# Identity transposes in five waits of TensorE ahead of the first y product

### What does this kernel compute?

```python
def _L0_attn_ref(x, W_qkv, temp, W_out, b_out):          # x: layer-normed input
    w = (x @ W_qkv.T).reshape(B, N, h, d).transpose(0, 2, 1, 3)
    norm = jnp.sqrt(jnp.sum(w * w, axis=-2, keepdims=True))
    w_normed = w / jnp.maximum(norm, 1e-12)
    logits = jnp.sum(w_normed * w_normed, axis=-1) * temp[None, :, :]
    Pi = jax.nn.softmax(logits, axis=1)
    Pi_n = Pi / (jnp.sum(Pi, axis=-1, keepdims=True) + 1e-08)
    dots = jnp.einsum('bhn,bhnd->bhd', Pi_n, w * w)[:, :, None, :]
    attn = 1.0 / (1.0 + dots)
    out = -(w * Pi[..., None]) * attn
    out = out.transpose(0, 2, 1, 3).reshape(B, N, D)
    return out @ W_out.T + b_out

x = x + _L0_attn_ref(_layernorm(x), W_qkv, temp, W_out, b_out)
x = x + _layernorm(x) @ weight.T + pooled @ disha        # pooled: sums of the normed x over groups of 64
```

### What was edited?

TensorE transposes the identity into a bank of `acc` that holds nothing of use: 10 times ahead of `pi_to_rows(0)`, 4 times ahead of `spread_pi(0, 0)`, 12 times ahead of `logit_strips(1, 1)`, 4 times ahead of `logit_tokens(1)` and 16 times ahead of `project_y(0, 0)`. Ahead of the burst of 12 it waits until ScalarE has emptied the bank. Nothing reads these results, and the next product in the bank overwrites them.

```diff
--- before.py
+++ after.py
@@ -65,6 +65,7 @@
     FIRST, LAST = -2, B + 2
     FILL = 2
     FIRST_ACT = 2
+    BEFORE_PI, BEFORE_SPREAD, BEFORE_STRIPS, BEFORE_TOKENS, BEFORE_Y = 10, 4, 12, 4, 16
 
     with ExitStack() as ctx:
         def sb(name, shape, dt=F32):
@@ -1111,6 +1112,11 @@
                 reach(pe, own_rows_ready, b + 1)
                 nc.tensor.matmul(pi_tot, widen_any[:], own_rows[:], start=True, stop=True).then_inc(tot_done, 1)
 
+            def keep_busy(n, bank):
+
+                for k in range(n):
+                    transpose(acc[:, bank, k % HT * P:(k % HT + 1) * P], ident[:])
+
             def stage_xn(b, h, free_sem, free):
 
                 reach(pe, xn_ready, 2 * b + h + 1)
@@ -1150,15 +1156,21 @@
 
             pe.wait_ge(wt_lo, 3)
             pe.wait_ge(widen_ready, 3 + STRIPS)
+            keep_busy(BEFORE_PI, 2)
             pi_to_rows(0)
+            keep_busy(BEFORE_SPREAD, 2)
             spread_pi(0, 0)
             head_totals(0)
             project_w(1, 2)
             project_w(1, 3)
             spread_pi(0, 1)
             stage_xn(2, 0, xt_lo_ready, 4)
+            pe.wait_ge(w_saved, GROUPS + 2)
+            keep_busy(BEFORE_STRIPS, 1)
             logit_strips(1, 1)
+            keep_busy(BEFORE_TOKENS, 1)
             logit_tokens(1)
+            keep_busy(BEFORE_Y, 1)
             project_y(0, 0)
             project_y(0, 1)
             stage_xn(2, 1, xt_lo_ready, 5)
```

### What does the profiler show before the change?

The page is one execution under the profiler, slowest core; times in us unless marked ns, Lnnn a source line. Parts: engine busy times, 40 slices in busy tenths (PEclk is TensorE's granted clock), DMA queues, the critical chain, the costliest instruction groups (busy, mean ns, idle before and its releaser), DMA issues.

```text
span 411.7 us, 8236 instructions
## 1 busy us (share of the span) xinstructions
PE 392.0 (95%) x2980; PEld 357.5 (87%) x2980; DVE 337.0 (82%) x833; ACT 288.6 (70%) x633; POOL 304.5 (74%) x310
## 2 busy tenths in 40 slices
PE   8877799999999999999999999999999999998896
PEld 8655789989898999989898999989898999987785
DVE  5989598888888898888888898898888896777774
ACT  3685479695977869695977869696977869483430
POOL 2407768979697888979797888969797888764632
PEclk9998699999999999999999999999999999999899
DMA  7600020411305050411305050311405020202022
GB/s 264 224 18 1 2 102 2 157 50 77 129 2 206 2 204 2 147 60 65 140 2 206 0 206 0 142 65 51 156 2 204 2 103 2 103 2 102 2 102 103
DMA packets 6248, 35.07 MB, mean 85 GB/s; under 512 B 896, under 2 KB 1856, under 8 KB 2368
## 3 DMA queue, kind: packets, MB, share of 16 engines
q1 hardware_dynamic: 5856, 34.21, 22.2%
q10 hardware_dynamic: 352, 0.33, 0.3%
HBM read 17.76 MB, written 16.78 MB: 84 GB/s over the span
## 4 chain that ended last, share of the span: by engine, by line
PE 85%; DVE 8%; ACT 2%; issue 1%; DMA 1%; POOL 1%; DVEq 0%; ACTq 0%; SPq 0%; POOLq 0%
PE acc L1043 45%; PE acc L1032 19%; PE stage L994 12%; PE logit L1079 4%; PE spread L1105 3%; DVE ln_stats L680 2%; PE logit L994 1%; DVE xt_lo L611 1%; DMA x_tok<-in_L_attn_x_dram 1%; DVE x L792 1%; ACT w_sq L455 1%; DVE ln_stats L801 1%; DVE x1t_lo L611 1%; ACT xn L503 0%; POOL ln_rstd L357 0%
## 5 line engine op out<-in xcount | busy, mean ns | idle before, releaser
L339 POOL TENSOR_TENSOR x<-x,z_scaled 128x512 f32<-128x512 f32 x60 | 77.9, 1311 | 16.5 <-ACT z_scaled L473 16.5
L326 POOL TENSOR_TENSOR u_lo<-u_ch,u_hi 128x1024 fp32r<-128x1024 f32 x29 | 69.8, 2406 | 13.7 <-ACT u_hi L463 13.7
L331 POOL TENSOR_TENSOR x_tok<-x_tok,bias 128x2048 f32<-128x2048 f32 x16 | 73.7, 4611 | 0.0
L1043 PE MATMUL acc<-wo_hi,u_hi 128*128 128x256 f32 x256 | 55.1, 297 | 3.0 <-DVE u_lo L768 2.0
L445 ACT ACTIVATE x1t_hi<-stage 128x1024 fp32r<-128x1024 f32 x31 | 31.8, 1027 | 36.2 <-PE stage L994 36.1
L792 DVE TENSOR_TENSOR x<-x_tok,acc 128x512 f32<-128x512 f32 x64 | 42.2, 678 | 16.9 <-PE acc L1043 16.9
L1043 PE MATMUL acc<-wf_hi,x1t_hi 128*128 128x256 f32 x256 | 54.8, 296 | 0.1
L357 POOL TENSOR_TENSOR ln_rstd<-ln_var,neg_half 128x8 f32<-128x8 f32 (+1 forms) x32 | 51.5, 1610 | 2.5
L1043 PE MATMUL acc<-wo_hi,u_lo 128*128 128x256 f32 x256 | 52.4, 287 | 0.0
L1043 PE MATMUL acc<-wo_lo,u_hi 128*128 128x256 f32 x256 | 52.4, 287 | 0.0
L503 ACT ACTIVATE xn<-x_tok,ln_rstd 128x256 f32<-128x256 f32 x116 | 49.6, 508 | 3.7 <-POOL ln_rstd L357 3.6
(11 more groups left out here) (114 smaller groups left out, 903.9 us busy)
## 6 DMA issues: line engine op xcount, KB each, us to landing
x_tok<-in_L_attn_x_dram SPq DMA_DIRECT2D x15, 1024.0 KB, 5.6
out_dram<-x SPq DMA_DIRECT2D x15, 1024.0 KB, 4.2
x_tok<-in_L_attn_x_dram SPq DMA_DIRECT2D x2, 512.0 KB, 5.8
out_dram<-x SPq DMA_DIRECT2D x2, 512.0 KB, 2.6
raw_q<-in_L_attn_W_qkv_dram ACTq DMA_DIRECT2D x1, 256.0 KB, 5.5
raw_f<-in_L_ffn_weight_dram SPq DMA_DIRECT2D x1, 256.0 KB, 5.1
raw_o<-in_L_attn_W_out_dram SPq DMA_DIRECT2D x1, 256.0 KB, 5.4
bias<-in_L_attn_b_out_dram SPq DMA_DIRECT2D x1, 128.0 KB
```

The source lines that it names most:

```text
L326: nc.gpsimd.tensor_tensor(u_lo[:, c], u_ch[:, c], u_hi[:, c].bitcast(F32), ALU.subtract).then_inc(u_lo_ready, 1)
L331: nc.gpsimd.tensor_tensor(x_tok[:, slot], x_tok[:, slot], bias[:].unsqueeze(1).to_broadcast([P, TILES, D]), ALU.add).then_inc(biased, 1)
L339: nc.gpsimd.tensor_tensor(x1[:, q, pair], x1[:, q, pair], z_scaled[:, pair], ALU.add).then_inc(out_ready, 1)
L1043: ins = nc.tensor.matmul(acc[:, bank, j * D:(j + 1) * D], a[:, c, tok], w[:, c], start=(n == 0 and c == 0), stop=(n == 2 and c == CH - 1))
```

### What were the times without the change?

| | |
|---|---|
| time, median of 3 runs | 411.96 us (411.71 to 413.07) |
| the profiled execution's own time | 413.41 us |
| its span in the profile | 411.7 us |
| TensorE busy | 392.0 us, 95% of the span |
| VectorE, GpSimd, ScalarE busy | 82%, 74%, 70% |
| chain that ended last | TensorE 85%, VectorE 8% |
| mean granted clock of TensorE | 0.983 |

### What was expected?

It took the chain of softmax, u and its split, then from 43.9 us half-clock TensorE, as the bound; 2.59 + 0.37 = 2.96 us, of which 2.7 counted: 412.0 - 2.7 = 409.3 us, range 408.6 to 411.2.

### Faster or slower?

New time over old: 0.9954, so close to no change.

| | before | after |
|---|---|---|
| time, median of 9 runs each, side by side | 412.21 us (411.57 to 413.77) | 410.66 us (409.76 to 411.17) |
| the profiled execution's own time | 413.41 us | 410.94 us |
| its span | 411.7 us | 409.2 us |
| TensorE busy | 392.0 us | 393.4 us |
| mean granted clock in it | 0.983 | 0.995 |

The ratio of after to before is 0.9954, with a 95% interval of 0.9939 to 0.9969: 1.9 us faster (0.0046 x 412), 1.3 to 2.5 by the interval. The medians differ by less, 412.21 - 410.66 = 1.55 us, since the times of before fall into two groups (five of 411.57 to 412.21 us, four of 413.07 to 413.77). The forecast was 2.7 us faster.

The account below looks back on a forecast made before the run.

Parts of the forecast that it names:

- the bursts are free while they fit: Five waits of TensorE: at full clock bursts of 1.1, 0.4, 1.3, 0.4 and 1.7 us fit and add nothing to the path.
- the dip from 33 to 36 us: Earlier half-clock stretch: removing it gives nothing, since ScalarE waits there for GpSimd's rstd until 35.4 us.
- nothing takes the gain back: Behind the staging: GpSimd ends its bias sums at 57.4 us, then TensorE sets the pace; the gain lasts to the end.
- the 2.7 us: Dip from 43.4 to 50 us, over y 0, y 1 and staging: removal gives 2.59 + 0.37 = 2.96 us, 2.7 taken.
- the case in between: Between full gain and a late, slow y product (413.5 us): one shorter dip may stay, for 410.7 us.

### Why was the prediction right in its mechanism and too large in its size?

**The main cause.** The change takes away a stretch in which TensorE ran at half clock on the critical path. In the profiled executions the 24 matmuls of y 0 and y 1 and the staging behind them took 6.70 us, nearly all of it at a granted clock of 0.50 (the 1.2 GHz level, from 43.1 to 50.0 us; the fall came at 43.1 and not at about 43.4, as said of the profile before), and 4.00 us at 1.00 (2.4 GHz) after the change, 2.70 us less. ScalarE, which waited for that staging, waited 1.86 us instead of 4.57, and the span went from 411.7 to 409.2 us. By the times of nine runs each the kernel is 1.9 us faster (ratio 0.9954, interval 0.9939 to 0.9969). With the 16 transposes ahead of the y product as the only addition it was as much (ratio 0.9954), and with all but these 16 the executions with a mean clock of 0.996 or less took 411.38 us or more and those with 0.999 or 1.000 took 410.06 or less. The Trainium skill, "TensorE: Matmul & The Clock Gate", section "What's actually happening", says that the clock is halved or full by how busy TensorE has lately been. The traces agree in this: in the eight profiles each fall of the clock ahead of the last matmul came in a wait of TensorE or within 1.5 us behind one, and in the kernel after, with no wait longer than 0.98 us left between 29 and 44 us, the clock is 1.00 there. They also show that not every wait brings a fall: the same waits of 1.26 and 0.56 us between 29 and 32 us were followed by half clock in one execution (0.50 at 34 us) and by full clock in another (1.00).

**Right: the bursts are free while they fit.** The prediction priced a transpose at 0.109 us and said that each burst ends within its wait. From start to end the bursts took 1.25, 0.60, 1.47, 0.66 and 1.91 us, each 0.15 to 0.26 more than priced, but they still fitted. Behind the bursts of 12 and 16 there were 0.27 and 0.26 us of idle time left, and from the start of the projection w(1, 1), at about 28 us, to the first y matmul it was 16.17 us with and without them. With 32 transposes alone ahead of the y product the kernel took 411.90 us, as much as before the change (ratio 0.9996), so a burst that overruns its wait is paid for: 32 at 0.109 us are 3.5 us in a wait of 2.0.

**Right: the dip from 33 to 36 us costs nothing.** It was argued from ScalarE, which there waits for GpSimd's rstd, the scale of the layer norm. With the bursts of 10 and 4 alone the dip was gone from the profile, and the kernel took 412.33 us, ratio 1.0007, no gain. From w(1, 1) to the first y matmul it was 16.16 us in an execution with this dip and in one without.

**Right: nothing takes the gain back.** The first staging of x1, which is x with the attention added, began 2.58 us earlier and the span ended 2.5 us earlier. The prediction said that GpSimd would end its bias sums just when it would be wanted next. It ended them at 57.6 us and went on at 57.66 without idling; before, the same work began at 60.23 behind 2.79 us of idle time, and 60.23 - 2.58 = 57.65. There was nothing left to spare.

**Mis-sized: the saving, for the typical execution.** The prediction subtracted 2.7 us from 412.0, the median, and got 409.3; measured were 410.66 against 412.21, 1.55 us between the medians. The 2.7 us had been read from an execution that itself took 413.41 us, and 413.41 - 2.7 = 410.7. This execution was of the kind with the most half-clock time. With the unchanged kernel run again, executions with a mean clock of 0.983 took 412.90 to 413.65 us and those with 0.988 to 0.996 took 411.57 to 412.31. In one of the second kind y and the staging took 6.07 us instead of 6.70, and it lacked the dip near the end, worth 0.74 us; with the bursts of 10 and 4 alone an execution had a dip over y of half the length, and y took 4.61 us instead of 5.46. The median of the nine runs of before is, by its time, of the second kind, so the typical execution had less to gain than the profiled one.

The kernel after still has a dip near the end: seven of its nine executions had a clock of 0.995 or 0.996 and took 410.53 to 411.17 us, and the other two, with 0.999 and 1.000, took 409.95 and 409.76. In the profile the remaining dip lies from 381.5 to 385.0 us, in and behind a wait of 1.74 us. It was there before (the clock is 0.57 from 384 to 388 us) and the prediction didn't look at it. But even without it no execution came down to 409.3 us. Only one of the seven was profiled; that the others have their half clock in the same place, and why, is not shown.

**Right: the 2.7 us, in the execution that it was read from.** The prediction had 2.59 us for the matmuls and 0.37 for the staging, 2.96 together, and took off 0.26, since the pieces of the chain overlap a little. In the profiled executions y and the staging took 2.70 us less, 2.35 and 0.35. The 24 matmuls behind the wait took 3.11 us at full clock and not the 2.87 of a later 24, because that 2.87 is counted from the end of the work ahead of it, into which its first matmul reaches. The kernel with 32 transposes ahead of the y product shows both counts: there the 24 take 2.87 us from the end of the burst (47.18 to 50.06 us) and 3.12 from their own start (46.94).

**Luck: the case in between.** The prediction also named 410.7 us, for one shorter dip that stays, and measured were 410.66. It spoke of the stretch around the y product; none stayed there in the profile, and the one that stayed is the one near the end. The numbers agree by chance.

**Which burst does it.** The 16 ahead of the y product alone took the kernel to 410.51 us, ratio 0.9954, that of the whole change; the bursts of 12, 4 and 16 gave 0.9961. Without the 16, with the other four, the ratio was 0.9958, but there the outcome changed from one execution to the next: six at a clock of 0.999 or more took 409.74 to 410.06 us, four with a dip 411.38 to 412.65, and the profiled one of these had the clock at 0.50 over y. The section of the Trainium skill named above also says that the hardware's watch on activity does not start anew with the kernel, and that the moment at which the clock first rises differs from run to run for this reason. The runs agree, for a fall in mid-kernel, as far as the dip over y began at 43.1, at 42.0 and at 44.2 us in three executions in which nothing ahead of it but early bursts differed. Why it fell in four executions of ten and not in the other six is not shown by any run here beyond that. Whether the bursts of 10, 4, 12 and 4 add anything to the 16 can't be told either: the intervals overlap.

### What carries over to other kernels?

Look at the granted clock behind each stretch in which TensorE waits, not only at the waits: a wait of 2.0 us that costs nothing by itself was followed here by a product up to 2.35 us longer than need be (5.46 against 3.11). Filling such a wait with transposes into a free bank is free as long as the burst ends before the data come, so size it below the wait (16 for 2.0 us gave 0.46%; 32 gave nothing), and place it where the product behind it lies on the path. And when a saving is read from one profiled execution, subtract it from that execution's own time, and ask whether the others have the same to lose.

### What did the runs show of the hardware that was not expected?

- The same kernel has executions with different half-clock stretches: by the mean granted clock, 0.983 to 0.996 for the kernel before (411.57 to 413.65 us in ten executions). The clock fell over y although no single wait of TensorE ahead of it was longer than 2.0 us.
- The cost of a stretch of about 3.4 us at 1.2 GHz depends on where it falls: nothing at 33 to 36 us, 1.5 us over y 0 and y 1 (4.61 against 3.11 us), 0.56 to 0.86 us near the end.
- One burst of 16 transposes (1.9 us) in the last of three waits was enough for the clock to stay at 1.00 in the execution that was profiled, though TensorE still idled 1.62 and 0.49 us just ahead.
- Bursts that filled the earlier waits but not the last left the clock up in six executions of ten.
